# Indirect DMAs of a graph network: gathers without a bounds check, a larger descriptor scratch, node tiles 128 partitions wide

## The chip, the cores and the metric

The kernel runs on one core of a Trainium2 chip. The metric is the device time of one execution in microseconds, as the median of several executions. Engines are called as the profile calls them: PE (TensorE), PEld (its weight loads), DVE (VectorE), ACT (ScalarE), POOL (GpSimd), SP (SyncE).

## The reference

Four graph network layers, each with a residual and a layer norm ahead of it, on 12,500 nodes with 64 features and 400,000 edges sorted by destination:

```
h = max(layernorm(x), 0); x = x + layer(h, edges)      # four times
layer 0: segment_sum(relu(h[src] + edge_attr10 @ W_edge + b), dst), two linear layers, batch norm over the nodes
layer 1: segment_max(relu([h[dst], h[src] - h[dst]] @ W1 + b1) @ W2 + b2, dst)
layer 2: segment_sum(((h @ W.T + b) * out_deg**-0.5)[src], dst) * in_deg**-0.5
layer 3: softmax-weighted segment sum of relu(h[src] + edge_attr64), norms, linear, batch norm, relu, linear
```

What matters here is `[src]`: each layer picks a row of 64 floats (256 bytes) of a table in HBM for every one of its 400,000 edges, by a list of row numbers.

## The kernel before, in words

The program is a row of stages, each a block in which all engines run their own streams: `edge0`, `runs`, `node0` (two blocks, called the first and the second below), `edge1`, `node12(1)`, `edge2`, `node12(2)`, `edge3`, `node3`. A stage starts when the one before it has ended.

**Edge stages.** The edges are cut into two halves that overlap a little, and a block takes 1024 edges of each. 196 blocks make a stage: two by hand and the rest in a loop of two blocks per turn. For a block, SP loads the source numbers (`e_idx`, in `edge0` as a part of `e_sd`), and POOL issues 16 indirect gathers (`gather`, L304 to L310): 8 columns times 2 halves, each of 128 rows of 256 bytes into 128 partitions of `e_g`. A stage has 3136 of them. PE turns `e_g` to features by edges and adds the edge part, DVE runs scans along the edges (running sum or maximum that restarts at each node), PE turns the result back, ACT copies it to SBUF and stores it to `stream` in HBM. All tiles are there twice; POOL waits for the numbers of the block and for PE's use of `e_g` two blocks ago, and for nothing else. Each gather carries `bounds_check=top`, a register with the last valid row, and `oob_is_err=False`: rows beyond it are skipped.

**Node stages.** The nodes lie as 125 partitions (`NP`) by 100 columns (`NT`), taken in 10 chunks of 10 columns (`CH`). `fetch` (L998 to L1007) issues 10 gathers per chunk on POOL, one per column, into `n_ag`, 125 partitions by 64 floats (128 floats in `node3`): row `row_at` of `stream` is the finished sum of that node. DVE copies the numbers of a chunk to `n_ix` (`next_index`, L1009), waits for the gathers of its chunk and computes; it hands the buffer back with `used`. There are two buffers. In the second block of `node0`, POOL scatters instead (L1325 to L1328): for each column the rows of `n_own` go to `own_at_start` at row `first_at`, the node's first edge; a node without edges has a number beyond the end (1 << 22 is added) and is skipped by the bounds check with `top = E - 1`. DVE waits there for scatters of a chunk to have landed before it fills that buffer again.

Of the kernel before, what the change touches and what calls it, by code (L numbers as in the profile page):

```python
# [65 lines left out]
def gnn_kernel(nc, x, src, dst, ea10, ea64, w, out):  # L66
# [38 lines left out]
    with root:  # L105
# [39 lines left out]
        row_at = sb("row_at", [NP, NT + CH], I32)  # L145
        first_at = sb("first_at", [NP, NT + CH], I32)
# [185 lines left out]
        def edge0():  # L332
            with Stage() as ctx:
# [41 lines left out]
                with nc.Block() as block:  # L375
# [41 lines left out]
                    @block.gpsimd  # L417
                    def _(pool):
                        def g_block(it, par):
                            pool.wait_ge(idx_in[par], 64 * (it + 1))  # L420
                            wait_reuse(pool, z_ready[Q - 1][par], it)
                            pool.sem_inc(begun, 1)
                            gather(g[par], table0, sd[par], gathered[par], top)
                        top = pool.to_reg(N - 1)
                        rounds(pool, g_block)
# [130 lines left out]
        def edge1():  # L556
            with Stage() as ctx:
# [23 lines left out]
                with nc.Block() as block:  # L581
# [29 lines left out]
                    @block.gpsimd  # L611
                    def _(pool):
                        top = pool.to_reg(N - 1)

                        def g_block(it, par):
                            pool.wait_ge(idx_in[par], 32 * (it + 1))
                            wait_reuse(pool, g_turned[Q - 1][par], it)
                            pool.sem_inc(begun, 1)
                            gather(g[par], table1, idx[par], gathered[par], top)
                        rounds(pool, g_block)  # L620
# [77 lines left out]
        def edge2():  # L698
            with Stage() as ctx:
# [12 lines left out]
                with nc.Block() as block:  # L712
                    @block.sync
                    def _(sp):
                        def load(it, par):
                            rows = block_rows(sp, 2 * it + par)
                            wait_reuse(sp, gathered[par], it * GOT)
                            sp.sem_inc(loading, 1)
                            load_rows(sp, idx[par], src, rows, idx_in[par], 1)
                            wait_reuse(sp, scanned[Q - 1][par], it)  # L720
                            sp.sem_inc(loading, 1)
                            load_mask(sp, same[par], same_d, rows, same_in[par])
                        rounds(sp, load)

                    @block.gpsimd
                    def _(pool):
                        top = pool.to_reg(N - 1)

                        def g_block(it, par):
                            pool.wait_ge(idx_in[par], 32 * (it + 1))  # L730
                            wait_reuse(pool, g_turned[Q - 1][par], it)
                            pool.sem_inc(begun, 1)
                            gather(g[par], table2, idx[par], gathered[par], top)
# [38 lines left out]
        def edge3():  # L772
            with Stage() as ctx:
# [23 lines left out]
                with nc.Block() as block:  # L797
# [16 lines left out]
                    def _(pool):  # L814
                        top = pool.to_reg(N - 1)

                        def g_block(it, par):
# [3 lines left out]
                            gather(g[par], table3, idx[par], gathered[par], top)  # L821
# [176 lines left out]
        def fetch(pool, ag, ix, table, got, ix_ready, used, begun, top):  # L998

            def one(c, it, par):  # L1000
# [65 lines left out]
        def runs():  # L1066
            with Stage() as ctx:
# [12 lines left out]
                with nc.Block() as block:  # L1080
# [22 lines left out]
                    def _(dve):  # L1103
# [23 lines left out]
                        then(nc.vector.memset(first_at[:], 0))  # L1127
                        then(nc.vector.tensor_copy(row_at[:, 0:NT], lastf[:]))
# [10 lines left out]
                        then(nc.vector.tensor_copy(first_at[:, 0:NT], none[:]))  # L1139
# [7 lines left out]
        def node0():  # L1147
            with Stage() as ctx:
                G = sb("n0_G", [P, NC * NPR * NP], F32, ctx)
                stats = sb("n0_stats", [P, NC // 2 * PIECES, 6], F32, ctx)  # L1150
                ag = [sb(f"n0_ag{i}", [NP, CH, F], F32, ctx) for i in range(2)]
                ix = [sb(f"n0_ix{i}", [NP, CH], I32, ctx) for i in range(2)]
# [19 lines left out]
                with nc.Block() as block:  # L1172
# [15 lines left out]
                    @block.gpsimd  # L1188
                    def _(pool):
                        fetch(pool, ag, ix, stream, got, ix_ready, used, begun, pool.to_reg(2 * H - 1))  # L1190

                    @block.vector
                    def _(dve):
# [14 lines left out]
                        def one(c, it, par):  # L1208
# [5 lines left out]
                            nc.vector.tensor_tensor(hs[:], ag[par][:], over_f(chunk(has, c)), ALU.mult).then_inc(s_d, 1)  # L1214
# [80 lines left out]
                own = [sb(f"n0_own{i}", [NP, CH, F], F32, ctx) for i in range(2)]  # L1295
                tab = [sb(f"n0_tab{i}", [NP, CH, F], F32, ctx) for i in range(2)]
                fx = [sb(f"n0_fx{i}", [NP, CH], I32, ctx) for i in range(2)]
                s_d, s_a, begun, std, back, storing, turned_in, lin, tabbed = (ctx.sem(f"n0b_{n}") for n in (
                    "dve", "act", "scatters_begun", "roots", "back", "stores_begun", "turned", "lin", "tabbed"))
                normalised, owned, summed = ctx.pair("n0b_normed"), ctx.sem("n0b_owned"), ctx.sem("n0b_summed")  # L1300
                stored, scattered = ctx.pair("n0b_stored"), dma_pair("n0b_scattered")
                DB = steps("x", *Normed.names)
                with nc.Block() as block:
                    @block.sync
                    def _(sp):
                        def one(c, it, par):
# [4 lines left out]
                            sp.dma_start(node_view(own_d)[:, bass.ds(t_at, CH), :], own[par][:]).then_inc(stored[par], 16)  # L1311
# [22 lines left out]
                    def _(dve):  # L1334
                        def residual(c, it, par):
# [9 lines left out]
                        def own_part(it, par):  # L1345
# [5 lines left out]
                            nc.vector.tensor_tensor(own[par][:], pA[0:NP, 0:NPR, :].rearrange("p i (a f) -> p (i a) f", a=2),  # L1351
# [49 lines left out]
        def node12(layer):  # L1401

            tag = f"n{layer}"
            with Stage() as ctx:
                ag = [sb(f"{tag}_ag{i}", [NP, CH, F], F32, ctx) for i in range(2)]
                ix = [sb(f"{tag}_ix{i}", [NP, CH], I32, ctx) for i in range(2)]
# [21 lines left out]
                with nc.Block() as block:  # L1428
# [18 lines left out]
                    @block.gpsimd  # L1447
                    def _(pool):
                        fetch(pool, ag, ix, stream, got, ix_ready, used, begun, pool.to_reg(2 * H - 1))

                    @block.vector
                    def _(dve):
# [6 lines left out]
                        def normed(it, par):  # L1459
# [9 lines left out]
                            if layer == 1:  # L1469
                                step("less", nc.vector.tensor_tensor(cr[:], cr[:], over_f(chunk(pen, c)), ALU.add))  # L1470
                                step("max", nc.vector.tensor_tensor(cr[:], cr[:], ag[par][:], ALU.max))
                                step("bias", nc.vector.tensor_tensor(cr[:], cr[:], over_n(b2r[:]), ALU.add))
                                step("masked", nc.vector.tensor_tensor(cr[:], cr[:], over_f(chunk(has, c)), ALU.mult))
                            else:
                                step("sum", nc.vector.tensor_tensor(cr[:], cr[:], ag[par][:], ALU.add))
# [55 lines left out]
        def node3():  # L1531
            with Stage() as ctx:
                G = sb("n3_G", [P, NC * CH * NP], F32, ctx)
                ag = [sb(f"n3_ag{i}", [NP, CH, 2 * F], F32, ctx) for i in range(2)]
                ix = [sb(f"n3_ix{i}", [NP, CH], I32, ctx) for i in range(2)]
# [34 lines left out]
                with nc.Block() as block:  # L1570
# [33 lines left out]
                    def _(pool):  # L1604
                        pool.wait_ge(s_patch, 16)
                        fetch(pool, ag, ix, stream3, got, ix_ready, used, begun, pool.to_reg(2 * H - 1))

                    @block.vector
                    def _(dve):
# [19 lines left out]
                        def messages(it, par):  # L1629
# [3 lines left out]
                            num, den = (ag[par][:, :, k * F:(k + 1) * F] for k in range(2))  # L1633
# [158 lines left out]
```

## Time and profile before

| | |
|---|---|
| median of 3 runs | 17752.64 us (17749.36 to 17759.48) |
| the profiled execution, its time | 17755.15 us |
| its span in the profile | 17753.4 us |
| indirect DMAs on POOL, 128 partitions (edge stages) | 12,544 |
| indirect DMAs on POOL, 125 partitions (node stages) | 400 gathers, 100 scatters |
| POOL busy | 13163.8 us, 74% |

The profile is of one execution, 1.75 us of whose time lie outside the span. A busy instruction on POOL is here always the issuing of one indirect DMA; the transfer itself is not in it. "Idle before, issue" is time between two instructions in which the engine waited for nothing that the profile shows.

### The profile page before, as it was taken

What the parts mean: (1) busy time and instruction counts of PE and PEld (TensorE: products, weight loads), DVE (VectorE), ACT (ScalarE), POOL (GpSimd) and SP (SyncE); (2) the same over time, 40 slices, a digit from 0 to 9 for tenths busy, and PEclk for the clock granted to TensorE, in tenths of its full rate; (3) what the DMA queues carried; (4) which work ended last, traced back from release to release, by engine and by line L of the source; (5) the groups of instructions that cost most, each with busy time, mean ns of one, the idle gap of its engine ahead of it and who ended that gap; (6) DMA issues with size and microseconds to landing.
All of it is one profiled execution on the core that took longest, in us unless ns stands there. A gap on an engine that the chain in (4) does not pass through costs nothing. (4 is left out here: it accounts for less than half of the span.)

```text
span 17753.4 us, 144687 instructions
## 1 busy us (share of the span) xinstructions
PE 6537.9 (37%) x36852; PEld 5679.9 (32%) x36852; DVE 6800.4 (38%) x7637; ACT 2370.1 (13%) x4095; POOL 13163.8 (74%) x13058
## 2 busy tenths in 40 slices
PE   4666665554333333333311111111113333333333
PEld 4555555554222222222211111111103333333333
DVE  5555555553322223333321111111125555555555
ACT  1111111111111111111000000000002222222222
POOL 6777777776777777777777777777777777777775
PEclk7666666676566666666655555555556666666665
DMA  3333333332344444344322222222224444444442
GB/s 94 92 92 92 90 92 92 91 93 59 78 100 100 100 100 100 100 100 101 81 54 63 63 63 63 64 63 63 63 52 130 137 137 137 137 137 137 137 136 74
DMA packets 2549418, 1664.84 MB, mean 94 GB/s; under 512 B 1757693, under 2 KB 2059576, under 8 KB 2549254
## 3 DMA queue, kind: packets, MB, share of 16 engines
q1 hardware_dynamic: 1666054, 616.14, 13.9%
q0 software_dynamic: 428608, 431.63, 11.4%
q10 hardware_dynamic: 454720, 616.68, 9.8%
q8 instruction: 13, 0.21, 0.0%
q14 instruction: 23, 0.19, 0.0%
HBM read 919.12 MB, written 743.42 MB: 94 GB/s over the span
## 5 line engine op out<-in xcount | busy, mean ns | idle before, releaser
L307 POOL DMA_INDIRECT e_g<-table,e_idx x9408 | 9375.4, 997 | 3083.3 <-issue 3010.5
L307 POOL DMA_INDIRECT e_g<-table,e_sd x3136 | 3128.7, 998 | 1099.8 <-issue 1009.3
L833 PE MATMUL e_zT<-ident,e_g 128*128 128x128 f32 x3136 | 874.3, 374 | 2841.0 <-DMA e_g<-table,e_idx 2841.0
L329 DVE TENSOR_TENSOR_SCAN e_R<-e_same,e_R,e_gT 128x512 f32<-128x512 bf16 x392 | 502.0, 1281 | 3631.5 <-PE e_gT L744 3611.0
L537 DVE TENSOR_TENSOR e_hot_low<-e_numbers,e_low 128x1024 bf16<-128x1024 f32 x784 | 956.4, 1220 | 1980.3 <-PE e_cnt L443 1962.5
L744 PE MATMUL e_gT<-ident,e_g 128*128 128x128 f32 x1568 | 385.9, 428 | 3433.0 <-DMA e_g<-table,e_idx 3433.0
L833 PEld LDWEIGHTS e_zT<-ident,e_g 128*128 128x128 f32 x3136 | 710.7, 279 | 2878.3 <-DMA e_g<-table,e_idx 2619.5
L688 DVE TENSOR_TENSOR_SCAN e_R<-e_reset,e_R,e_zW 128x512 f32<-128x512 bf16 x392 | 501.8, 1280 | 2859.4 <-PE e_zW L645 2831.7
L462 PE MATMUL e_zT<-e_eaT,e_wpad 80*128 80x128 f32 x6272 | 1429.1, 372 | 0.0
L744 PEld LDWEIGHTS e_gT<-ident,e_g 128*128 128x128 f32 x1568 | 307.6, 224 | 3503.8 <-DMA e_g<-table,e_idx 3503.8
L967 ACT COPY e_o<-e_oT 128x512 f32<-128x512 f32 x784 | 458.0, 586 | 7104.7 <-PE e_oT L958 7084.0
L462 PEld LDWEIGHTS e_zT<-e_eaT,e_wpad 80*128 80x128 f32 x6272 | 1310.9, 290 | 0.0
L459 PE MATMUL e_zT<-ident,e_g 128*128 128x128 f32 x3136 | 920.8, 391 | 1029.4 <-DMA e_g<-table,e_sd 1014.6
L638 PE MATMUL e_gT<-ident,e_g 128*128 128x128 f32 x1568 | 385.8, 428 | 2187.6 <-DMA e_g<-table,e_idx 2187.6
L459 PEld LDWEIGHTS e_zT<-ident,e_g 128*128 128x128 f32 x3136 | 745.3, 292 | 1095.1 <-DMA e_g<-table,e_sd 1076.4
L894 DVE TENSOR_TENSOR_SCAN e_max<-e_same,e_max,e_zT 128x512 f32<-128x512 bf16 x392 | 502.3, 1281 | 1372.1 <-PE e_zT L835 1372.1
L638 PEld LDWEIGHTS e_gT<-ident,e_g 128*128 128x128 f32 x1568 | 307.4, 224 | 2243.4 <-DMA e_g<-table,e_idx 2243.4
L958 PE MATMUL e_oT<-ident,e_R 128*128 128x128 f32 x4704 | 897.8, 341 | 183.2 <-DVE e_R L688 181.5
L958 PEld LDWEIGHTS e_oT<-ident,e_R 128*128 128x128 f32 x4704 | 776.0, 217 | 447.2 <-DVE e_R L688 446.0
L835 PE MATMUL e_zT<-ident,e_eh 128*128 128x128 f32 x3136 | 818.4, 355 | 0.0
L539 DVE TENSOR_TENSOR e_hot_high<-e_numbers,e_high 128x784 bf16<-128x784 f32 x784 | 756.4, 965 | 0.0
L443 PE MATMUL e_cnt<-e_hot_low,e_hot_high 128*98 128x128 bf16 x6272 | 502.4, 233 | 608.0 <-DVE e_hot_high L539 608.0
(232 smaller groups left out, 10586.0 us busy)
## 6 DMA issues: line engine op xcount, KB each, us to landing
stream<-e_o ACTq DMA_DIRECT2D x1176, 256.0 KB, 3.7
e_same<-same_d SPq DMA_DIRECT2D x1568, 128.0 KB, 3.1
stream<-e_o ACTq DMA_DIRECT2D x392, 512.0 KB
e_g<-table,e_idx POOLq DMA_INDIRECT x9408
own_at_start<-e_zero SPq DMA_DIRECT2D x196, 512.0 KB
e_own<-own_at_start SPq DMA_DIRECT2D x784, 128.0 KB
e_eh<-in_edge_attr SPq DMA_DIRECT2D x784, 128.0 KB
maxes<-e_max ACTq DMA_DIRECT2D x196, 512.0 KB
```

The costliest lines, as they stand in the source:

```text
L307: nc.gpsimd.indirect_dma_start(g[:, j * P + half * F:j * P + (half + 1) * F], None, table, IND(ap=idx[:, half * T + j:half * T + j + 1], a ...
L443: mm = nc.tensor.matmul(cnt[s // 2], hot_high[s % 2][:, j, :], hot_low[s % 2][:, j, :], start=False, stop=False, skip_group_check=True)
L459: nc.tensor.matmul(in_order(zT[q])[:, jj, :], g[par][:, j * P:(j + 1) * P], ident[:], start=True, stop=False)
L462: mm = nc.tensor.matmul(in_order(zT[q])[:, jj, :], wpad[:, half * T + j, :], eaT[par][:, half * P:(half + 1) * P], start=False, stop=(half ...
L537: nc.vector.tensor_tensor(hot_low[s % 2][:], numbers[:, 0:P].unsqueeze(1).to_broadcast([P, T, P]), lv.to_broadcast([P, T, P]), ALU.is_equal)
L539: nc.vector.tensor_tensor(hot_high[s % 2][:], numbers[:, 0:HB].unsqueeze(1).to_broadcast([P, T, HB]), hv.to_broadcast([P, T, HB]), ALU.is_ ...
L638: mm = nc.tensor.transpose(in_order(gT[q])[:, jj, :], g[par][:, j * P:(j + 1) * P], ident[:])
L744: mm = nc.tensor.transpose(in_order(gT[q])[:, jj, :], g[par][:, j * P:(j + 1) * P], ident[:])
L833: nc.tensor.matmul(in_order(zT[q])[:, jj, :], g[par][:, j * P:(j + 1) * P], ident[:], start=True, stop=False)
L835: mm = nc.tensor.matmul(in_order(zT[q])[:, jj, :], eh[par][:, j, :, :].rearrange("p h f -> p (h f)"), ident[:], start=False, stop=True)
L894: nc.vector.tensor_tensor_scan(top_[par][:, at_], piece(same[par], q), zT[q][:], top_[par][:, q * HALF:q * HALF + 1], ALU.mult, ALU.max).t ...
L958: mm = nc.tensor.transpose(oT[q][:, jj, :, :].rearrange("p h f -> p (h f)"), in_order(piece(R, q))[:, jj, :], ident[:])
```

## The change

Three edits. First, `gather` and `fetch` no longer pass `bounds_check` and `oob_is_err`, and the registers for it are gone; the scatter keeps its check. Second, the program is built with 65,536 bytes of descriptor scratch per partition. Third, `n_ag`, `n_ix`, `n_own`, `n_fx` and the lists `row_at` and `first_at` have 128 partitions. Gathers and scatters then take all 128; the computing reads partitions 0 to 124 as before. In the three new partitions `row_at` is 0 (a valid row, read for nothing) and `first_at` is 1 << 22 (skipped by the scatter's check). The second block of `node0` clears both `n_own` tiles on DVE first.

```diff
-        row_at = sb("row_at", [NP, NT + CH], I32)
-        first_at = sb("first_at", [NP, NT + CH], I32)
+        row_at = sb("row_at", [P, NT + CH], I32)
+        first_at = sb("first_at", [P, NT + CH], I32)
...
-        def gather(g, table, idx, s, top):
+        def gather(g, table, idx, s):
             for j in range(T):
                 for half in range(2):
                     nc.gpsimd.indirect_dma_start(
                         g[:, j * P + half * F:j * P + (half + 1) * F], None, table,
-                        IND(ap=idx[:, half * T + j:half * T + j + 1], axis=0),
-                        bounds_check=top, oob_is_err=False).then_inc(s, 16)
+                        IND(ap=idx[:, half * T + j:half * T + j + 1], axis=0)).then_inc(s, 16)
...
-                        top = pool.to_reg(N - 1)
...
                 for t in range(CH):
-                    nc.gpsimd.indirect_dma_start(ag[par][:, t, :], None, table, IND(ap=ix[par][:, t:t + 1], axis=0),
-                                                 bounds_check=top, oob_is_err=False).then_inc(got[par], 16)
+                    nc.gpsimd.indirect_dma_start(ag[par][:, t, :], None, table, IND(ap=ix[par][:, t:t + 1], axis=0)
+                                                 ).then_inc(got[par], 16)
...
-                        then(nc.vector.memset(first_at[:], 0))
-                        then(nc.vector.tensor_copy(row_at[:, 0:NT], lastf[:]))
+                        then(nc.vector.memset(first_at[:], 1 << 22))
+                        then(nc.vector.tensor_copy(row_at[0:NP, 0:NT], lastf[:]))
...
-                ag = [sb(f"n0_ag{i}", [NP, CH, F], F32, ctx) for i in range(2)]
-                ix = [sb(f"n0_ix{i}", [NP, CH], I32, ctx) for i in range(2)]
+                ag = [sb(f"n0_ag{i}", [P, CH, F], F32, ctx) for i in range(2)]
+                ix = [sb(f"n0_ix{i}", [P, CH], I32, ctx) for i in range(2)]
...
-                own = [sb(f"n0_own{i}", [NP, CH, F], F32, ctx) for i in range(2)]
+                own = [sb(f"n0_own{i}", [P, CH, F], F32, ctx) for i in range(2)]
...
                     def _(dve):
+                        for i in range(2):
+                            nc.vector.memset(own[i][:], 0.0).then_inc(blank, 1)
+                        dve.wait_ge(blank, 2)
...
-    nc = bacc.Bacc("TRN2", target_bir_lowering=False, num_devices=1)
+    nc = bacc.Bacc("TRN2", target_bir_lowering=False, num_devices=1, dynamic_dma_scratch_size=65536)
```

## Rows read from the trace of the kernel before

**Rows 1.** The page: busy time of PE, DVE and POOL, and POOL's 40 slices.
```profile
PE 6537.9 (37%) x36852; PEld 5679.9 (32%) x36852; DVE 6800.4 (38%) x7637; ACT 2370.1 (13%) x4095; POOL 13163.8 (74%) x13058
...
POOL 6777777776777777777777777777777777777775
```

**Rows 2.** Groups by line on POOL: count, busy us, mean ns, idle before, releasers.
```profile
L307 POOL DMA_INDIRECT e_g<-table,e_idx x9408 | 9375.4, 997 | 3083.3 <-issue 3010.5 <-DMA e_idx<-in_src 71.5 <-PE e_zT L835 1.2
L307 POOL DMA_INDIRECT e_g<-table,e_sd x3136 | 3128.7, 998 | 1099.8 <-issue 1009.3 <-DMA e_sd<-in_dst 88.6 <-PE e_zT L462 1.8
L1005 POOL DMA_INDIRECT n_ag<-stream,n_ix x400 | 532.4, 1331 | 246.5 <-issue 161.9 <-DVE n_ix L1455 43.3 <-DVE n_ix L1197 35.7
L1326 POOL DMA_INDIRECT own_at_start<-n_own,n_fx x100 | 125.0, 1250 | 70.0 <-issue 70.0
```

**Rows 3.** The timeline of POOL in edge0, in mid-stage: start, us, operation, idle before.
```profile
2010.22 1.00 POOL L307 DMA_INDIRECT e_g<-table,e_sd  x1 [0.30 <-issue]
2011.52 0.99 POOL L307 DMA_INDIRECT e_g<-table,e_sd  x1 [0.30 <-issue]
2015.29 0.99 POOL L307 DMA_INDIRECT e_g<-table,e_sd  x1 [2.78 <-issue]
2016.59 0.99 POOL L307 DMA_INDIRECT e_g<-table,e_sd  x1 [0.30 <-issue]
...
2049.13 1.00 POOL L307 DMA_INDIRECT e_g<-table,e_sd  x1 [0.30 <-issue]
```

**Rows 4.** The same timeline: first and last long pause of edge0, edge1, edge3.
```profile
238.07 1.00 POOL L307 DMA_INDIRECT e_g<-table,e_sd  x1 [2.07 <-issue]
...
4087.70 0.99 POOL L307 DMA_INDIRECT e_g<-table,e_sd  x1 [2.86 <-issue]
...
4781.93 0.99 POOL L307 DMA_INDIRECT e_g<-table,e_idx  x1 [1.91 <-issue]
...
8612.99 0.99 POOL L307 DMA_INDIRECT e_g<-table,e_idx  x1 [1.92 <-issue]
...
13460.53 0.99 POOL L307 DMA_INDIRECT e_g<-table,e_idx  x1 [2.88 <-issue]
...
17313.52 0.99 POOL L307 DMA_INDIRECT e_g<-table,e_idx  x1 [3.29 <-issue]
```

**Rows 5.** Answers by line: ns min/median/max, first and last start, DMA to landing.
```profile
L1005 POOL DMA_INDIRECT n_ag<-stream,n_ix x400: 1241/1259/1902, 4267.5 to 17663.2; - x134
...
DMA to landing us min/median/max: 2.8/3.0/6.0
...
L1005 POOL DMA_INDIRECT n_ag<-stream,n_ix x100: 1241/1260/1895, 8785.8 to 8953.6; - x100
...
L1005 POOL DMA_INDIRECT n_ag<-stream,n_ix x100: 1241/1256/1893, 17503.2 to 17663.2; - x100
...
L1326 POOL DMA_INDIRECT own_at_start<-n_own,n_fx x100: 1188/1190/1775, 4466.0 to 4620.0; - x100
...
L307 POOL DMA_INDIRECT e_g<-table,e_idx x3101: 991/997/1014, 12999.7 to 17298.8; - x194
```

**Rows 6.** Stretches by engine: PE, PEld, DVE, ACT, POOL; edge0 and edge3.
```profile
85.00:4232.00 4147.00, 2496.59 (x17598) 2372.75 (x17598) 2137.64 (x2355) 525.93 (x974) 3128.67 (x3136) 0.69 0.34 91
...
13311.00:17457.00 4146.00, 1503.06 (x9344) 1465.99 (x9344) 2417.74 (x2925) 1047.10 (x1947) 3124.45 (x3136) 0.66 0.47 136
```

**Rows 7.** Waits of DVE on these transfers, by stage: us in total, times, longest.
```profile
DVE n_hs L1214 <- DMA n_ag<-stream,n_ix: 106.6, 10, 12.6
DVE n_fx L979 <- DMA own_at_start<-n_own,n_fx: 65.0, 8, 14.1
...
DVE n_cr L1468 <- DMA n_ag<-stream,n_ix: 56.1, 10, 13.4
...
DVE n_cr L1468 <- DMA n_ag<-stream,n_ix: 70.6, 10, 13.5
...
DVE n_mx L1634 <- DMA n_ag<-stream,n_ix: 63.5, 10, 18.2
```

**Rows 8.** A DVE memset of 4 KB per partition, and DVE's wait before the second block's first step.
```profile
L501 DVE MEMSET e_zero<- 128x1024 f32 x1 | 0.9, 912 | 0.2 <-issue 0.2
...
4449.10 0.82 DVE L1338 TENSOR_TENSOR X<-X,n_pC 125x640 f32<-125x640 f32 x1 [2.73 <-PE n_pC L1362]
```

More of the change, by code:

```diff
@@ L422, in g_block @@
                             pool.sem_inc(begun, 1)
-                            gather(g[par], table0, sd[par], gathered[par], top)
-                        top = pool.to_reg(N - 1)
+                            gather(g[par], table0, sd[par], gathered[par])
                         rounds(pool, g_block)
@@ L612, in _ @@
                     def _(pool):
-                        top = pool.to_reg(N - 1)
                         def g_block(it, par):
@@ L618, in g_block @@
                             pool.sem_inc(begun, 1)
-                            gather(g[par], table1, idx[par], gathered[par], top)
+                            gather(g[par], table1, idx[par], gathered[par])
                         rounds(pool, g_block)
@@ L726, in _ @@
                     def _(pool):
-                        top = pool.to_reg(N - 1)
                         def g_block(it, par):
@@ L732, in g_block @@
                             pool.sem_inc(begun, 1)
-                            gather(g[par], table2, idx[par], gathered[par], top)
+                            gather(g[par], table2, idx[par], gathered[par])
                         rounds(pool, g_block)
@@ L814, in _ @@
                     def _(pool):
-                        top = pool.to_reg(N - 1)
                         def g_block(it, par):
@@ L820, in g_block @@
                             pool.sem_inc(begun, 1)
-                            gather(g[par], table3, idx[par], gathered[par], top)
+                            gather(g[par], table3, idx[par], gathered[par])
                         rounds(pool, g_block)
@@ L996, in chunks, with fetch @@
                     body(2 * it + 1, it, 1)
-        def fetch(pool, ag, ix, table, got, ix_ready, used, begun, top):
+        def fetch(pool, ag, ix, table, got, ix_ready, used, begun):
             def one(c, it, par):
@@ L1138, in _ @@
                         then(nc.vector.tensor_tensor(none[:], none[:], first[:], ALU.add))
-                        then(nc.vector.tensor_copy(first_at[:, 0:NT], none[:]))
+                        then(nc.vector.tensor_copy(first_at[0:NP, 0:NT], none[:]))
                         dve.wait_ge(s_a, 2)
@@ L1189, in _ @@
                     def _(pool):
-                        fetch(pool, ag, ix, stream, got, ix_ready, used, begun, pool.to_reg(2 * H - 1))
+                        fetch(pool, ag, ix, stream, got, ix_ready, used, begun)
                     @block.vector
@@ L1213, in one @@
                             wait_reuse(dve, s_p, (c - 1) * len(PEQ) + PEQ["turned"])
-                            nc.vector.tensor_tensor(hs[:], ag[par][:], over_f(chunk(has, c)), ALU.mult).then_inc(s_d, 1)
+                            nc.vector.tensor_tensor(hs[:], ag[par][0:NP, :, :], over_f(chunk(has, c)), ALU.mult).then_inc(s_d, 1)
                             wait_reuse(dve, s_d, at(D, "masked", c))
@@ L1294, in node0 @@
                 ln = Normed(ctx, "n0")
-                own = [sb(f"n0_own{i}", [NP, CH, F], F32, ctx) for i in range(2)]
+                own = [sb(f"n0_own{i}", [P, CH, F], F32, ctx) for i in range(2)]
                 tab = [sb(f"n0_tab{i}", [NP, CH, F], F32, ctx) for i in range(2)]
-                fx = [sb(f"n0_fx{i}", [NP, CH], I32, ctx) for i in range(2)]
+                fx = [sb(f"n0_fx{i}", [P, CH], I32, ctx) for i in range(2)]
                 s_d, s_a, begun, std, back, storing, turned_in, lin, tabbed = (ctx.sem(f"n0b_{n}") for n in (
@@ L1300, in node0 @@
                 normalised, owned, summed = ctx.pair("n0b_normed"), ctx.sem("n0b_owned"), ctx.sem("n0b_summed")
+                blank = ctx.sem("n0b_blanked")
                 stored, scattered = ctx.pair("n0b_stored"), dma_pair("n0b_scattered")
@@ L1310, in one @@
                             sp.sem_inc(storing, 1)
-                            sp.dma_start(node_view(own_d)[:, bass.ds(t_at, CH), :], own[par][:]).then_inc(stored[par], 16)
+                            sp.dma_start(node_view(own_d)[:, bass.ds(t_at, CH), :], own[par][0:NP, :, :]).then_inc(stored[par], 16)
                             sp.dma_start(node_view(table1)[:, bass.ds(t_at, CH), :], tab[par][:]).then_inc(stored[par], 16)
@@ L1350, in own_part @@
                             dve.wait_ge(lin, c + 1)
-                            nc.vector.tensor_tensor(own[par][:], pA[0:NP, 0:NPR, :].rearrange("p i (a f) -> p (i a) f", a=2),
+                            nc.vector.tensor_tensor(own[par][0:NP, :, :], pA[0:NP, 0:NPR, :].rearrange("p i (a f) -> p (i a) f", a=2),
                                                     over_n(ownb[:]), ALU.add).then_inc(owned, 1)
@@ L1404, in node12 @@
             with Stage() as ctx:
-                ag = [sb(f"{tag}_ag{i}", [NP, CH, F], F32, ctx) for i in range(2)]
-                ix = [sb(f"{tag}_ix{i}", [NP, CH], I32, ctx) for i in range(2)]
+                ag = [sb(f"{tag}_ag{i}", [P, CH, F], F32, ctx) for i in range(2)]
+                ix = [sb(f"{tag}_ix{i}", [P, CH], I32, ctx) for i in range(2)]
                 carry = sb(f"{tag}_carry", [NP, F], F32, ctx)
@@ L1448, in _ @@
                     def _(pool):
-                        fetch(pool, ag, ix, stream, got, ix_ready, used, begun, pool.to_reg(2 * H - 1))
+                        fetch(pool, ag, ix, stream, got, ix_ready, used, begun)
                     @block.vector
@@ L1470, in normed @@
                                 step("less", nc.vector.tensor_tensor(cr[:], cr[:], over_f(chunk(pen, c)), ALU.add))
-                                step("max", nc.vector.tensor_tensor(cr[:], cr[:], ag[par][:], ALU.max))
+                                step("max", nc.vector.tensor_tensor(cr[:], cr[:], ag[par][0:NP, :, :], ALU.max))
                                 step("bias", nc.vector.tensor_tensor(cr[:], cr[:], over_n(b2r[:]), ALU.add))
@@ L1474, in normed @@
                             else:
-                                step("sum", nc.vector.tensor_tensor(cr[:], cr[:], ag[par][:], ALU.add))
+                                step("sum", nc.vector.tensor_tensor(cr[:], cr[:], ag[par][0:NP, :, :], ALU.add))
                                 step("scaled", nc.vector.tensor_tensor(cr[:], cr[:], over_f(chunk(in_scale, c)), ALU.mult))
@@ L1533, in node3 @@
                 G = sb("n3_G", [P, NC * CH * NP], F32, ctx)
-                ag = [sb(f"n3_ag{i}", [NP, CH, 2 * F], F32, ctx) for i in range(2)]
-                ix = [sb(f"n3_ix{i}", [NP, CH], I32, ctx) for i in range(2)]
+                ag = [sb(f"n3_ag{i}", [P, CH, 2 * F], F32, ctx) for i in range(2)]
+                ix = [sb(f"n3_ix{i}", [P, CH], I32, ctx) for i in range(2)]
                 part0, part1 = (sb(f"n3_{n}", [1, 2 * F], F32, ctx) for n in ("part0", "part1"))
@@ L1605, in _ @@
                         pool.wait_ge(s_patch, 16)
-                        fetch(pool, ag, ix, stream3, got, ix_ready, used, begun, pool.to_reg(2 * H - 1))
+                        fetch(pool, ag, ix, stream3, got, ix_ready, used, begun)
                     @block.vector
@@ L1632, in messages @@
                             dve.wait_ge(got[par], 16 * CH * (it + 1))
-                            num, den = (ag[par][:, :, k * F:(k + 1) * F] for k in range(2))
+                            num, den = (ag[par][0:NP, :, k * F:(k + 1) * F] for k in range(2))
                             nc.vector.reciprocal(mx[:], den).then_inc(s_h, 1)
```

## The prediction

> **What bounds the kernel now.** I read the busy shares first: POOL is busy 74% of the span and evenly in all slices, PE 37% and DVE 38% [rows 1]. Then the groups of POOL: its time is the issuing of indirect DMAs, 12,544 in the edge stages at 0.997 us and 500 in the node stages at 1.25 to 1.33 us, and in front of nearly each it stands idle for "issue", not for data [rows 2]. The timeline shows how: start follows start after 1.30 us, 0.997 of them busy and 0.30 gap (25 starts from 2016.59 to 2049.13 are 32.54 us, so 1.301) [rows 3]. In the node stages the transfers land 3 us after their issue [rows 5] and nobody on POOL waits for that. So an edge stage lasts 3136 x 1.301 = 4080 us plus pauses, four of them 16,320 us of the 17,753. The rest is five short blocks paced by the same kind of instruction, 155 to 170 us each, and some 400 us of starts, ends and the last pass, which the change leaves alone. Whatever an indirect DMA costs on POOL is paid 12,544 times on the path.
>
> **Part 1, node transfers 128 partitions wide.** A gather on 125 partitions takes 1.259 us at the median, one on 128 takes 0.997; both have the same check and the same row of 256 bytes [rows 2, 5]. The gap is 0.30 in both. I take it that the width makes the difference and that the wide ones cost 0.997 here too. That takes off 100 x 0.262 = 26.2 us in each of the four gather blocks. The mean of 1.331 lies above the median because gathers that meet a DVE instruction stretch; I leave that part, 0.07 each, where it is. For the scatter I take 1.190 down to 0.997, 19.3 us [rows 5]; no row shows one with skipped rows, of which each will have three, so its bounds are -19 and +19 us.
> Does the gain reach the end? DVE must have been waiting for these transfers in each block, or it becomes the bound. It waited 106.6, 65.0, 56.1, 70.6 and 63.5 us [rows 7]. Of node12(1) I take off the first wait, 13.4, and have 42.7 over 9 chunks, 4.7 per chunk, against 2.6 that the gathers get shorter. node3 has (63.5 - 18.2) / 9 = 5.0, node12(2) 6.3, the others more. That cover holds. But there is a second edge: the numbers of chunk c+1 are copied when DVE has finished chunk c-1. In node12(1) a chunk takes 17.0 us (99 intervals in 167.8) [rows 5], of which DVE works 17.0 - 4.7 = 12.3; landing 3.0 plus 12.3 is 15.3 us after the last issue of chunk c-1, while issuing chunk c will take 17.0 - 2.6 = 14.4. Two chunks then take 14.4 + 15.3, so one takes 14.85 and not 14.4: 0.45 x 9, 4 us, are given back. The same sum in node3 (99 intervals in 160.0, so 16.2 per chunk; 13.6 against 14.2) [rows 5] gives back 3. Part 1: 4 x 26.2 + 19.3 - 7 = 117 us. Three more rows per transfer, the wider index copies and the memsets of the lists cost nothing that a row could show. The two memsets of `n_own` (2.5 KB per partition, by 0.912 us for 4 KB about 0.6 each) [rows 8] stand at the head of DVE's stream in the second block, where it sat idle 2.73 us for PE [rows 8]; without that cover they would cost 1.2.
>
> **Part 2, the larger scratch.** In the edge stages every 112th gather comes late: 2.78 us of idle in place of 0.30 [rows 3]. I counted 27 such pauses per stage, 108 in all, the first after 113 gathers of each stage and each next one after exactly 112, whatever the stage does, and with none in a node block, which has 100 transfers. A count that starts anew in each stage and is blind to the loop of 32 is that of something that fills. First to last pause is 26 intervals, 2912 gathers, 3788.5 us at 1.301. Edge0 took 3849.6, edge1 3831.1, edge3 3853.0 [rows 4]: a pause is worth 2.35, 1.64 and 2.48 us, and edge2 looks like edge1. Together 27 x (2.35 + 1.64 + 1.64 + 2.48) = 219 us. That is all that part 2 can bring. What a scratch four times as large makes of it, no row shows. It is nothing if the pause is the clearing up of what was issued (1.64 / 112 = 0.015 us each), since four times as many entries then take four times as long. It is nearly all if the pause is a wait for the last transfers to land, of which it would have the length (3 us after an issue every 1.3), and only becomes rarer. And it is little if a second limit on outstanding transfers lies just above 113, which nothing in the trace excludes as it never has more. I take 60 us, with the ends 0 and 170.
> The Trainium skill has the sizes. The SBUF page ("SBUF — State Buffer", its size table) has a descriptor scratch of 16 KiB; "DMA: Bandwidth & Descriptors", sections Terms and The descriptor swizzle, has 16 bytes per descriptor and 9 per engine and side for a transfer to 128 partitions. 16,384 / 16 / 9 is 113.8, so 113 transfers fit and the next doesn't, which is the count of the trace; at 65,536 bytes 455 would fit, 6 pauses per stage would be left of 27, and the sum would have 170 us here and not 60.
>
> **Part 3, no bounds check on the gathers.** The check sits somewhere in the 0.997 us, or in the 0.30 of gap if the register has to be fetched; no instruction is separate, and no row has a gather without it. From below: nothing. From above I use how much the work in one instruction differs between two checked kinds with the same 125 partitions, gather 1.259 and scatter 1.190: 0.07 us [rows 5]. It is the nearest step in the trace that is due to what POOL computes per row and not to the layout; on 12,544 gathers it is 878 us. (In the node blocks little of it would arrive, as computed in part 1.) With opposite sign the same 0.07 bounds a loss. I take nothing: the duration is 991 to 1014 ns whatever the rows are [rows 5], and a comparison per list entry is small beside writing two descriptors for it. This is the weakest point of the sum, since 1 ns here is 12.5 us. If POOL gets faster, nobody stands in the way soon: PE is busy 2497 of 4147 us in edge0, DVE 2418 of 4146 in edge3 [rows 6].
>
> **The sum.** 17753.4 - 117 - 60 - 0 = 17,576 in the span, 17,578 with the 1.75 us around it. The profiled execution is 2.5 us above the median of the runs, so 17,575.
>
> **Rivals.** (B) *The check has a price.* Then all 12,544 gathers get shorter, by up to 0.07 us: 17,575 - 878 = 16,697. For it speaks that POOL is all issue and that checking with skipping means a decision for each row on both descriptor writers; against it that nothing in the durations varies. (C) *The scratch is the whole cause of the pauses and the check is free:* 17,575 - 110 = 17,465. For it speaks the restart of the count in each stage; against it that the length of a pause may grow with the number cleared. (D) *Slower:* the form without a check goes through a slower path, for example one that reports an error instead of skipping. The place is each of the 12,544 gathers. It decides from (117 + 60) / 12,544 = 0.014 us on, 1.4% of an issue; at 0.07 it is 17,575 + 878 = 18,453. Against it: there is less to do. (E) *It does not do what it says:* it isn't the width that makes node transfers slow but the DVE work beside them, and the pauses have nothing to do with the scratch: 17,750. Against it: the fastest of the 400 narrow gathers takes 1.241 us, above every wide one of edge3 [rows 5], with or without DVE beside it.
>
> **How the numbers follow.** Forecast 42% (its own range 17,500 to 17,640), B 30%, C 18%, D 5%, E 5%. The range goes from B's end to a forecast in which part 2 brings nothing and the scatter and half a nanosecond per gather go the wrong way (17,575 + 60 + 38 + 6): 16,650 to 17,680. A measurement of this kernel can tell about 0.2%, 35 us, from no change. Faster by more than that: the forecast, B and C, 90%. Within it 4%, most of E. Slower 6%: D and the rest of E.
>
> **What the profile will show.** Part 1: L1005 and L1326 with a median near 0.997 us, blocks of 100 gathers in 131 to 145 us in place of 159 to 169, DVE waits shorter by 20 to 25 us each and some "DVE n_ix" waits on POOL in node12(1). Part 2: the pauses at every 112th gather rarer, and their length tells which case: 2 to 3 us and rarer is the wait, four times as long is the clearing. Part 3: mean of L307 against 997 ns and the gap against 0.30. The prediction is wrong if L307 moves by more than 10 ns either way, or if gathers of 128 partitions in the node blocks stay above 1.2 us.

## The result

The changed kernel takes 16755.07 us at the median (16752.9 to 16757.9) against 17753.99: a ratio of 0.9437, 95% interval 0.9421 to 0.9454, or 999 us less. The forecast was 17,575; its range reached down to 16,650. The result lies 58 us from rival B, the price of the check, which had 30%.

The page of the changed kernel, POOL's groups (columns as in [rows 2]; `fetch` is now at L997, the scatter at L1319), and two answers by line: ns min/median/max, first and last start.

```profile
PE 6564.9 (39%) x36852; PEld 5710.0 (34%) x36852; DVE 6802.5 (41%) x7639; ACT 2370.5 (14%) x4095; POOL 12358.2 (74%) x13058
...
L307 POOL DMA_INDIRECT e_g<-table,e_idx x9408 | 8876.2, 943 | 2937.1 <-issue 2840.7
L307 POOL DMA_INDIRECT e_g<-table,e_sd x3136 | 2962.5, 945 | 1037.7 <-issue 939.3
...
L997 POOL DMA_INDIRECT n_ag<-stream,n_ix x400 | 415.7, 1039 | 260.2 <-issue 115.2 <-DMA stream<-n_part 46.2 <-DVE n_ix L1452 43.2
L1319 POOL DMA_INDIRECT own_at_start<-n_own,n_fx x100 | 101.5, 1015 | 70.5 <-DVE n_own L1348 40.6 <-issue 29.8
...
L307 POOL DMA_INDIRECT e_g<-table,e_idx x3136: 940/944/961, 12570.3 to 16483.8; - x196
...
L997 POOL DMA_INDIRECT n_ag<-stream,n_ix x400: 938/944/1598, 4037.7 to 16663.9; - x134
```

The kernel is bound as before: POOL is busy 74% of a shorter span. Three things changed in it. A gather of an edge stage takes 0.943 us and not 0.997 [rows 2], on 12,544 gathers 665 us of busy time. A node gather takes 0.944 at the median and not 1.259, a scatter 0.972 and not 1.190 [rows 5]. And the long pauses are gone, all of them. The waits of POOL show that in one row (us in total, times, longest), and the timeline shows the place in edge0 where the first pause stood in [rows 4], the 114th gather, the second of these two:

```profile
POOL e_g L307 <- issue: 3780.0, 12403, 0.3
...
229.03 0.94 POOL L307 DMA_INDIRECT e_g<-table,e_sd  x1 [0.30 <-issue]
230.28 0.94 POOL L307 DMA_INDIRECT e_g<-table,e_sd  x1 [0.30 <-issue]
```

No "issue" idle is longer than 0.3 us. The gap of 0.30 between two gathers is what it was. The pace is 1.25 us, and the edge stages last 3918, 3914, 3914 and 3914 us from the first gather to the end of the last. In the trace the 999 us are 665 of the edge gathers' busy time, some 215 of the pauses (108, each less the ordinary 0.30) and 125 of the five node blocks, which last 131, 132, 149, 138 and 134 us for 159, 155, 169, 165 and 161. That makes 1005; the stretches between these blocks took some 7 us more than before.

### The profile page after: what moved, and what is told of

Same layout as the page of the kernel before. It is cut to its first block and busy times, and to the rows that moved or that the text cites. A ratio compares the mean times of both kernels' runs of the same rounds, so it can differ in the third digit from the quotient of the medians.

```text
span 16753.7 us, 144683 instructions
## 1 busy us (share of the span) xinstructions
PE 6564.9 (39%) x36852; PEld 5710.0 (34%) x36852; DVE 6802.5 (41%) x7639; ACT 2370.5 (14%) x4095; POOL 12358.2 (74%) x13058
## 5 line engine op out<-in xcount | busy, mean ns | idle before, releaser
L307 POOL DMA_INDIRECT e_g<-table,e_idx x9408 | 8876.2, 943 | 2937.1 <-issue 2840.7
L307 POOL DMA_INDIRECT e_g<-table,e_sd x3136 | 2962.5, 945 | 1037.7 <-issue 939.3
L328 DVE TENSOR_TENSOR_SCAN e_R<-e_same,e_R,e_gT 128x512 f32<-128x512 bf16 x392 | 501.8, 1280 | 3420.7 <-PE e_gT L738 3400.2
L684 DVE TENSOR_TENSOR_SCAN e_R<-e_reset,e_R,e_zW 128x512 f32<-128x512 bf16 x392 | 501.7, 1280 | 2650.3 <-PE e_zW L641 2623.1
```

The costliest lines, as they stand in the source:

```text
L307: nc.gpsimd.indirect_dma_start(g[:, j * P + half * F:j * P + (half + 1) * F], None, table, IND(ap=idx[:, half * T + j:half * T + j + 1], a ...
```

## The experiments

**The three edits one by one.** Each in the kernel before, alone.

```diff
-                        IND(ap=idx[:, half * T + j:half * T + j + 1], axis=0),
-                        bounds_check=top, oob_is_err=False).then_inc(s, 16)
+                        IND(ap=idx[:, half * T + j:half * T + j + 1], axis=0)).then_inc(s, 16)
```

(and the same in `fetch`)

> The kernel before, with the bounds check taken off the edge and node gathers and nothing else. Theory (the check has a price): a 128-partition gather takes 0.943 us instead of 0.997, the pauses at every 112th gather stay, the 125-partition gathers get shorter by about 0.05 too; 12,544 x 0.054 = 677 us less, about 17,070 us. Rival (the larger scratch made each gather shorter, the check is free): 0.997 stays, 17,750 us.

It took 17102.54 us, 0.9632 (0.9616 to 0.9648), 647 us less. The groups and the longest pause:

```profile
L307 POOL DMA_INDIRECT e_g<-table,e_idx x9408 | 8876.0, 943 | 3113.7 <-issue 3027.3 <-DMA e_idx<-in_src 86.4
L307 POOL DMA_INDIRECT e_g<-table,e_sd x3136 | 2962.4, 945 | 1098.7 <-issue 1003.8 <-DMA e_sd<-in_dst 93.9 <-PE e_zT L461 0.9
...
POOL e_g L307 <- issue: 4031.1, 12428, 4.6
```

The whole 0.053 us per gather comes with this edit; the scratch is that of before. The pauses stay, one per 112 gathers, and even weigh a little more: "issue" idle is 4031 us where it was 4020 [rows 2].

```diff
-    nc = bacc.Bacc("TRN2", target_bir_lowering=False, num_devices=1)
+    nc = bacc.Bacc("TRN2", target_bir_lowering=False, num_devices=1, dynamic_dma_scratch_size=65536)
```

> The kernel before with 65,536 bytes of descriptor scratch and nothing else. Theory: all 108 pauses vanish and a gather stays at 0.997 us; 215 us less, about 17,540 us. Rival (the scratch also shortens each gather): 0.943 us per gather, about 16,870 us. Second rival (the pauses went away with the check): they stay, 17,750 us.

It took 17537.29 us, 0.9879 (0.9862 to 0.9895), 212 us less: no pause left and the gathers as they were.

```profile
L307 POOL DMA_INDIRECT e_g<-table,e_idx x9408 | 9369.0, 996 | 2934.9 <-issue 2850.1 <-DMA e_idx<-in_src 84.8
...
POOL e_g L307 <- issue: 3797.7, 12466, 0.3
```

The third edit alone is the part of the diff with `[NP, ...]` to `[P, ...]` for `ag`, `ix`, `own`, `fx`, `row_at` and `first_at`, with the values for the three new partitions and the clearing of `n_own`.

> The kernel before with gathers and scatters of the node stages on 128 partitions, checks and scratch as before. Theory: a node gather takes 0.997 us at the median like those of the edge stages and a scatter about 1.0; 100 transfers take some 135 us instead of 159 to 169 in each of the five blocks; about 110 us less, 17,640 us. Rival (the narrow form is slow only because of its check or of work beside it): 1.26 us stays, 17,750 us.

It took 17649.41 us, 0.9942 (0.9926 to 0.9959), 100 us less. One node block's gathers and the scatters:

```profile
L1006 POOL DMA_INDIRECT n_ag<-stream,n_ix x100: 992/997/1648, 4263.9 to 4399.9; - x100
...
L1328 POOL DMA_INDIRECT own_at_start<-n_own,n_fx x100: 966/972/1553, 4441.2 to 4571.1; - x100
```

So the width alone makes 0.997 of 1.259, with the check in place, and a scatter, in which the three new rows are skipped, takes 0.972 and not 1.190.

647, 212 and 100 are 959 of the 999 us. The rest is in how the edits meet, for which the first two were run together:

> The kernel before without the checks and with 65,536 bytes of scratch, node tiles still on 125 partitions. The pauses of the kernel without checks alone are worth 244 us in its trace, so 17,102.5 - 244 = 16,858 us; the changed kernel is then 103 us faster for its width. If pauses and checks did not touch each other, it would be 17,102.5 - 212 = 16,890.

It took 16866.66 us, 0.9498 (0.9483 to 0.9514). Without checks the larger scratch brings 236 us and not 212, and the width on top of both 112 and not 100. The first is as predicted from the pauses: with faster gathers they are longer, 244 us in the trace of the first experiment against 215. The second is no more than a run can vary: in the traces the five node blocks get 108 us shorter by the width with the checks in place and 111 without them, and the kernel before, taken beside the third experiment, spreads from 17,749 to 17,759 us by itself.

**How large must the scratch be?** The changed kernel with half of the new size:

```diff
-    ... dynamic_dma_scratch_size=65536)
+    ... dynamic_dma_scratch_size=32768)
```

> The changed kernel with 32,768 bytes of scratch instead of 65,536. Theory of space (16 bytes per descriptor, 9 per engine and gather, so 227 fit and a pause comes each time they are full): 13 pauses in each edge stage, 52 in all, 16,755 + 52 x 2 = 16,860 us. Rival (with more than a certain scratch, something else frees the oldest entries first, without waiting): no pause, 16,755 us, as with 65,536.

It took 16755.75 us, 0.9439 (0.9423 to 0.9455), the same as with 65,536, and "issue" idle was never over 0.3 us. The theory of space alone falls: where 227 gathers fit, thirteen pauses per stage were due and none came, just as six were due with 65,536.

To see what a pause is, I ran a bench: blocks of 256 indirect DMAs on POOL and nothing beside them, in groups of 16 that count on one semaphore, two semaphores in turn, as in the kernel. Its core (`...` stands for the call of a scatter, and `more` holds the check where a block has one):

```python
wait_reuse(pool, done[par], it * 256)
pool.sem_inc(begun, 1)
for j in range(16):
    at_ = IND(ap=list_[0:width, par * 16 + j:par * 16 + j + 1], axis=0)
    if kind == "scatter":
        ...
    else:
        i = nc.gpsimd.indirect_dma_start(rows[par][0:width, j, 0:cols], None, table, at_, **more)
    i.then_inc(done[par], 16)
```

> A bench, which leaves out the whole computation (the output is a copy of x): 15 blocks of 256 indirect DMAs on POOL, nothing beside them, scratch 16,384 bytes. Gathers of 256-byte rows with and without check for 128, 125 and 64 partitions, without for 127, 124, 120, 112, 96; 128 checked with the last 32 row numbers beyond the table; rows of 512 bytes; scatters with and without check. 
The answers by line for the 15 blocks, in this order: partitions 128, 128 with check, 125, 125 with check, 127, 124, 120, 112, 96, 64, 64 with check, 128 with check and 32 rows beyond the table, 128 with rows of 512 bytes; then scatters on 128 without and with check (ns min/median/max, first and last start):

```profile
L132 POOL DMA_INDIRECT rows<-in_x,idx x256: 942/947/1142, 15.3 to 337.8; - x128
L132 POOL DMA_INDIRECT rows<-in_x,idx x256: 994/1000/1012, 344.2 to 679.8; - x128
L132 POOL DMA_INDIRECT rows<-in_x,idx x256: 1182/1199/1221, 686.3 to 1068.5; - x128
L132 POOL DMA_INDIRECT rows<-in_x,idx x256: 1234/1250/1267, 1075.4 to 1471.1; - x128
L132 POOL DMA_INDIRECT rows<-in_x,idx x256: 2537/2542/2552, 1478.4 to 2323.0; - x128
L132 POOL DMA_INDIRECT rows<-in_x,idx x256: 1278/1283/1288, 2330.7 to 2735.6; - x128
L132 POOL DMA_INDIRECT rows<-in_x,idx x256: 977/980/998, 2741.4 to 3072.5; - x128
L132 POOL DMA_INDIRECT rows<-in_x,idx x256: 922/927/942, 3078.8 to 3393.1; - x128
L132 POOL DMA_INDIRECT rows<-in_x,idx x256: 908/913/922, 3399.4 to 3710.1; - x128
L132 POOL DMA_INDIRECT rows<-in_x,idx x256: 897/902/913, 3716.7 to 4024.8; - x128
L132 POOL DMA_INDIRECT rows<-in_x,idx x256: 935/941/958, 4031.1 to 4348.9; - x128
L132 POOL DMA_INDIRECT rows<-in_x,far x256: 996/1000/1011, 4355.1 to 4690.9; - x128
L132 POOL DMA_INDIRECT rows<-in_x,spread x256: 943/947/960, 4697.2 to 5019.7; - x128
...
L130 POOL DMA_INDIRECT target<-rows,spread x256: 967/972/1010, 5026.0 to 5354.4; - x128
L130 POOL DMA_INDIRECT target<-rows,spread x256: 982/985/996, 5360.8 to 5692.5; - x128
```

Three readings. The check costs a gather 0.053 us on 128 partitions, 0.051 on 125 and 0.039 on 64; skipped rows and longer rows change nothing; a scatter pays 0.013. (The kernel's own scatter takes 0.972 with the check, as much as the bench's without it; no run shows why.) The slow widths are 124, 125 and above all 127; but 120, which 16 does not divide either, is fast, so my rule of 16 was too coarse. The Trainium skill has the right one ("DMA: Bandwidth & Descriptors", section Why a DMA increments its semaphore by 16 and not by 1): a transfer is spread over the largest number up to 16 that divides its rows. That is 16 for 128, 15 for 120, 5 for 125, 4 for 124 and 1 for 127, and the durations rise in this order, 0.947, 0.980, 1.199, 1.283 and 2.542; so far the trace agrees, while the number of engines itself stands in no row.

The pauses: with 128 and 120 partitions the 114th and the 226th transfer of each block had 1.7 to 2.1 us of idle before them and not 0.30, with 64, 96, 112, 124 or 125 partitions none had. (The block on 127 partitions, by that rule on one engine, paused 32 times in 256, 3.7 to 4.2 us each.) A count of transfers is excluded; but by space 125, 124, 112 and 96 should have had pauses too.

> The same bench with 20,480 bytes of scratch. By space: a pause after 142 gathers of 128 partitions, none in 256 gathers of 64. If instead a limit near 128 transfers frees the oldest first without waiting: no pause at all, in any block.

> The same bench with 8,192 bytes of scratch. By space: pauses after 56 gathers of 128 partitions and 102 of 64, four in a block of 128. A pause that is the wait for the last transfers to land stays as long as with 16,384 bytes; one that is the clearing up of entries gets half as long.

With 20,480 bytes the gathers on 128 partitions had no pause (142 were expected to fit), and those on 125 had one at every 48th, which they never had with 16,384. With 8,192 bytes those on 128 had none either, in blocks of 256, and those on 124 had one at every 16th. (127 partitions paused 16 times with 20,480 bytes and 80 times with 8,192.) The timelines of POOL at these places, first 125 partitions with 20,480 bytes (pause at the 50th gather of the block), then 124 with 8,192 (the 16th):

```profile
749.83 1.18 POOL L132 DMA_INDIRECT rows<-in_x,idx  x1 [0.30 <-issue]
752.30 1.20 POOL L132 DMA_INDIRECT rows<-in_x,idx  x1 [1.29 <-issue]
```

```profile
2521.64 1.28 POOL L132 DMA_INDIRECT rows<-in_x,idx  x1 [0.30 <-issue]
2525.38 1.29 POOL L132 DMA_INDIRECT rows<-in_x,idx  x1 [2.46 <-issue]
```

So neither size nor count decides by itself. The Trainium skill has 16 bytes per descriptor and, for a transfer to 128 partitions, 8 descriptors for an engine's rows and one more on each side ("DMA: Bandwidth & Descriptors", sections Terms and The descriptor swizzle). By an estimate from that, a transfer takes as many places as an engine has rows, plus one, for the other widths too. The places where these two widths pause then have one thing in common: what fits is 113 for 128 partitions and 16,384 bytes (9 each, 1024 places), 49 for 125 and 20,480 (26 each, 1280 places): 113 is 7 x 16 + 1 and 49 is 3 x 16 + 1. Where nothing was seen it is 39 = 2 x 16 + 7 (125, 16,384), 142 = 8 x 16 + 14, 56 = 3 x 16 + 8, 227 = 14 x 16 + 3, 455 = 28 x 16 + 7. (Where the sizes divide exactly, one place seems to stay free: 112 partitions, 8 each, would fit 128 = 8 x 16 and had no pause, and 124 with 8,192 bytes, 32 each, would fit 16 and paused before the 16th.) That gave a new theory: when the scratch is full, POOL frees the complete groups of 16 that share a semaphore, for which the last transfer of the newest one must have landed. If only one transfer was issued after it, POOL stops; if more were, it has landed and nothing is seen. (Two are enough: with 96 partitions and 16,384 bytes 146 = 9 x 16 + 2 fit, and no pause came.) It was put to two tests.

> A bench like the one before (no computation, the output is not written), scratch 16,384 bytes, gathers without check unless said. Theory: 113 gathers of 128 partitions fill the scratch; room is then made by waiting for transfers to land, up to the last complete group that counts on one semaphore, and this costs time only if that group ends one gather before. Groups of 16, 14, 8 and 7 (113 = 7 x 16 + 1 = 8 x 14 + 1 = 14 x 8 + 1 = 16 x 7 + 1) then pause at every 112th, groups of 12 (9 x 12 + 5) never. Rival (the pause comes from the fill alone): every group size pauses at 113. Widths by the number of engines that divides them: 126 (14 engines) and 121 (11), 100 (10) between 0.98 and 1.20 us, each slower the fewer engines. Price of the check: 0.054 at 128 and 0.036 to 0.043 at 64 rows; if it is a fixed part and one per row, 32 rows cost 0.03 to 0.04 and 16 rows 0.03; if it were per row alone, 0.013 and 0.007.

(The bench's output is a copy of x, as in the one before.) The pauses came in groups of 16, 14, 8 and 7, each at the 114th gather and 112 later, and in groups of 12 there was none in 264. POOL's waits in the block of 16 and in that of 12, the timeline around the 114th gather, then the groups of the blocks with 126, 121, 100, 32, 32 with check, 16, 16 with check (their means):

```profile
POOL rows L123 <- issue: 81.1, 255, 2.0
...
POOL rows L123 <- issue: 74.7, 245, 0.3
...
154.99 0.94 POOL L123 DMA_INDIRECT rows<-in_x,idx  x1 [0.30 <-issue]
157.93 0.95 POOL L123 DMA_INDIRECT rows<-in_x,idx  x1 [2.00 <-issue]
...
L123 POOL DMA_INDIRECT rows<-in_x,idx x256 | 250.2, 977 | 82.8 <-issue 77.7 <-PEq L112 5.1
L123 POOL DMA_INDIRECT rows<-in_x,idx x256 | 257.0, 1004 | 85.8 <-issue 77.7 <-PEq L112 8.1
L123 POOL DMA_INDIRECT rows<-in_x,idx x256 | 253.6, 991 | 81.9 <-issue 77.7 <-PEq L112 4.2
L123 POOL DMA_INDIRECT rows<-in_x,idx x256 | 220.9, 863 | 81.8 <-issue 77.7 <-PEq L112 4.1
L123 POOL DMA_INDIRECT rows<-in_x,idx x256 | 231.3, 903 | 83.0 <-issue 77.7 <-PEq L112 5.3
L123 POOL DMA_INDIRECT rows<-in_x,idx x256 | 214.5, 838 | 82.9 <-issue 77.7 <-PEq L112 5.2
L123 POOL DMA_INDIRECT rows<-in_x,idx x256 | 224.9, 878 | 82.9 <-issue 77.7 <-PEq L112 5.2
```

The same transfers, the same scratch, the same fill: whether POOL stops depends on where a group ends. (In this bench a group is at once a turn of POOL's stream and the transfers that share a semaphore; which of the two counts, no run separates.) The check costs 0.040 us at 32 and at 16 rows: it is mostly a price per instruction and hardly one per row, as the whole gather is (0.838 us for 16 rows, 0.947 for 128). Of the widths, 121 (11 engines) and 100 (10) take 1.004 and 0.991, 126 (14) takes 0.977: between the fast and the slow ones as expected, though 100 rows on 10 engines cost less than 121 on 11, so the number of engines is not all.

The other test is the sharpest, since it goes against intuition: the kernel before with less scratch.

```diff
+    nc = bacc.Bacc("TRN2", target_bir_lowering=False, num_devices=1, dynamic_dma_scratch_size=8192)
```

> The kernel before with 8,192 bytes of scratch, half of what it had, and nothing else. Theory (what counts is where the fill ends within a group of 16, here 56 = 3 x 16 + 8, so that the last full group has long landed): no pauses in the edge stages, about 17,537 us as with 65,536 bytes. Rival (smaller is worse: the same pause twice as often): about 17,965 us.

It took 17532.66 us, 0.9877 (0.9860 to 0.9893), against 17537.29 with 65,536 bytes.

```profile
POOL e_g L307 <- issue: 3801.0, 12475, 0.3
```

Half the scratch removes the pauses as fully as four times the scratch. "Larger" was never the point.

**What a pause consists of.** The traces have the moment at which each transfer landed. In the first block of the bench with 16,384 bytes, the 112th, 113th and 114th gather, and the time from the 112th's start to its landing:

```profile
154.39 0.94 POOL L132 DMA_INDIRECT rows<-in_x,idx  x1 [0.30 <-issue]
155.64 0.95 POOL L132 DMA_INDIRECT rows<-in_x,idx  x1 [0.30 <-issue]
158.57 0.95 POOL L132 DMA_INDIRECT rows<-in_x,idx  x1 [1.99 <-issue]
...
DMA to landing us min/median/max: 2.4/2.4/2.4
```

The group's last transfer has landed at 156.8, only 0.2 us into the idle time, and the next gather starts 1.80 us after that. These 1.80 us return: they follow each pause's landing on 128 partitions in the benches and, in the kernel before, the landings of the first pauses of edge2. They are shorter where fewer transfers are given back: 1.07 us for 48 (125 partitions, 20,480 bytes), 0.69 for 15 (124 partitions, 8,192 bytes), 0.60 for 7 and 0.56 for 3 (127 partitions, 16,384 and 8,192 bytes). All lie on 0.52 us plus 0.0114 per transfer given back, worked out from these five values. So a pause is both: a wait for a landing, and then a clearing up that grows with the number of transfers, 1.3 of the 2 us here. The clearing shows only where POOL had to wait: on 96 partitions 144 transfers were to be given back, the last of which had landed 1 us before the end of the 146th issue, and the idle time stayed at 0.30. Why it costs nothing then is open.

The blocks on 124 and 127 partitions also show what happens where not even one group is complete: POOL stops until the last transfer of all has landed. With this addition, made after the fact, the theory gives the place of each of the 176 pauses of the four benches and gives no pause where there was none.

## Why the prediction was wrong

**Direction, bound and place were right.** An indirect DMA's cost on POOL is paid 12,544 times on the path, and with faster ones nobody else became the bound. But the prediction had named its own sign of being wrong, a mean of L307 more than 10 ns off 997, and it moved by 54.

**Part 3 is the step that failed.** It took nothing for the check. It costs 0.053 us per gather, 647 us in a kernel of its own, two thirds of the result. The bound from above, 0.07 from gather against scatter, held, though by luck: that step is not one of the check (without it the bench's scatter, 0.972, is slower than its gather, 0.947). That 16,697 of rival B was only 58 us off is luck too: its 878 us for the check are 213 more than the 665 that the edge gathers lost, and its 60 for the pauses 155 less than the 215 that went. The reason given for "nothing" was that the duration doesn't vary with the rows. Each edge gather has 128 rows and skips none, so this shows only that the price does not hang on which rows they are. That skipped rows cost nothing is shown by the bench (0.0 us for 32 of them). Neither says anything on a price that every gather pays, and that is what there is: 0.039 to 0.040 for 16 to 64 rows, 0.053 for 128. The second reason, that a comparison is small beside writing two descriptors, rested on no row. With 1 ns at 12.5 us and no row on it, the likeliest value could not be argued to be zero, and the chance of B was too low.

**Part 2: the size was wrong.** The 219 us that all pauses together are worth were right (212 measured); 60 were taken of them and 170 were called the end. Both came from the picture that a buffer four times as large must fill four times as rarely. Two of the three cases were half right, as a pause is a wait for a landing and a clearing up behind it (0.0114 us per transfer, where 0.015 was taken). But it takes the fill ending just behind a group, and the new size ends elsewhere. The sum by the Trainium skill's figures, 170, was wrong for the same reason: its count of 113 is that of the trace, but of the six pauses per stage that it left none came.

**Part 1 held.** 117 us were predicted, 100 measured alone (108 in the traces) and 112 on top of the others. The scatter did better (0.972 for 0.997 taken). The four gather blocks did a little worse: in the first block of node0 the 100 gathers take 137 us in the third experiment and not the 132 of the sum, with the median at 0.997 and the longest at 1.65, so the stretch beside DVE's instructions, which the sum took as constant, grew. The wait for the row numbers in node12(1) came, but larger and not in every second chunk: 4 us were predicted, and POOL waits 8.3 us for "DVE n_ix" in the third experiment and 9.5 in the changed kernel, three times in each. The 100 gathers take 150 and 149 us there, beyond the 131 to 145 that were forecast for a block.

**Rivals.** C, the check free and the scratch the cause of the pauses, falls in its first half with the first experiment, where the check alone is worth 647 us; the larger scratch leaves the gathers at 0.996 (second experiment). D falls, since the unchecked form is faster. E falls: width by itself gives the fast form (third experiment), and the scratch by itself takes the pauses away (second).

## What to carry to other kernels

Where POOL issues one small indirect DMA after the other, count them and treat each nanosecond of the instruction as multiplied; pass a bounds check only where rows really can lie beyond the table, and choose the number of partitions so that 16 or a number close to it divides it, padding lists with a harmless row if need be. A regular pause at a fixed count of transfers was here a full descriptor scratch meeting a group of transfers that had not landed yet: move the size (either way) or the number of transfers in a group, and look whether it goes. A duration that doesn't vary with the data speaks against a price that hangs on the data, never against one that every instruction pays.

## What the hardware showed that I had not expected

A gather of 16 rows takes POOL 0.838 us and one of 128 rows 0.947, so the instruction is nearly all fixed cost, and 0.30 us of gap come on top whatever the form. 127 rows take 2.54 us, 2.7 times as long as 128. And halving the descriptor scratch made the kernel 219 us faster (17751.42 to 17532.66). What stays open: why a gather stretches from 0.94 to 1.6 us beside some DVE instructions of the node stages (of the 400 node gathers of the changed kernel 138 have none beside them, and those take at most 0.953), while the gathers of the edge stages never exceed 0.961 in edge3; what POOL does in the 0.52 us and 0.0114 us per transfer behind a landing, and why only then; and whether it is the shared semaphore or the turn of POOL's stream that makes a group.
